# Cross attention and routed experts on one core: counted engine loops written out as straight programs

**Profiler page.** How to read it: one execution, slowest core, us unless ns; L and a number is a source line. 1 busy time by engine, 2 the same in 40 slices (tenths; PEclk the granted TensorE clock), 3 DMA queues, 4 the chain that set the end, 5 groups by cost and what they waited for, 6 DMA issues and landing times.

```text
span 1516.8 us, 24556 instructions
## 1 busy us (share of the span) xinstructions
PE 1395.7 (92%) x6927; PEld 1158.9 (76%) x6927; DVE 1007.9 (66%) x2497; ACT 827.0 (55%) x2317; POOL 233.5 (15%) x251
## 2 busy tenths in 40 slices
PE   4899999999999999999999978999978997999991
PEld 3688888788788787887888856888866885777771
DVE  4677787677677677777778765444343334999983
ACT  4466666566466566565666654211132224889980
POOL 2122222122122221221222210000001111100003
PEclk9999999999999999999999986999978998999995
DMA  7006110110110110110110043444572224661146
GB/s 248 27 25 185 43 40 22 45 45 25 33 45 25 33 45 25 33 45 25 39 44 25 16 155 110 131 128 128 162 261 77 83 90 159 206 217 48 49 140 208
DMA packets 113611, 132.15 MB, mean 87 GB/s; under 512 B 38437, under 2 KB 77973, under 8 KB 112914
## 3 DMA queue, kind: packets, MB, share of 16 engines
q1 hardware_dynamic: 104050, 102.01, 21.7%
q0 software_dynamic: 6320, 23.07, 4.6%
q10 hardware_dynamic: 3168, 6.29, 1.1%
HBM read 90.98 MB, written 40.37 MB: 87 GB/s over the span
## 4 chain that ended last, share of the span: by engine, by line
PE 83%; DVE 6%; issue 4%; ACT 2%; DMA 2%; POOL 1%; ACTq 1%; DVEq 0%; SPq 0%; POOLq 0%
PE score_ps L277 11%; PE score_ps L279 10%; PE score_ps L278 10%; PE k_ps L277 6%; PE pT_ps L1265 6%; PE k_ps L278 6%; PE k_ps L279 6%; PE o_ps L277 4%; PE o_ps L279 4%; PE o_ps L278 4%; PE qv_ps L277 4%; PE qv_ps L278 4%; PE qv_ps L279 4%; PE turn_ps L1363 2%; PE turn_ps L1344 1%
## 5 line engine op out<-in xcount | busy, mean ns | idle before, releaser
L1070 ACT ACTIVATE probs<-probs,small 112x375 f32<-112x375 f32 x256 | 152.8, 599 | 88.5 <-DVE small L1168 88.5
L1164 DVE CUSTOM_DVE_ANT_0 probs<-score_ps,mask_sb 112x375 f32<-112x375 f32 x256 | 134.4, 545 | 77.1 <-PE score_ps L279 76.8
L386 DVE TENSOR_TENSOR chunk_lo<-expert_sb,chunk_hi 128x512 fp32r<-128x512 f32 x252 | 159.9, 687 | 19.8 <-ACT chunk_hi L381 19.6
L1009 POOL TENSOR_TENSOR small<-small,minus_half 112x4 f32<-112x4 f32 x64 | 76.1, 1188 | 567.2 <-DVE small L1178 567.2
L381 ACT CAST chunk_hi<-expert_sb 128x512 fp32r x252 | 145.2, 620 | 29.7 <-PE score_ps L279 11.1
L1102 ACT CAST pT_hi<-pT_ps 125x448 fp32r<-125x448 f32 x192 | 96.8, 539 | 96.8 <-PE pT_ps L1265 95.7
L1233 DVE TENSOR_TENSOR pT_lo<-pT_ps,pT_hi 125x448 fp32r<-125x448 f32 x192 | 113.4, 617 | 22.9 <-ACT pT_hi L1102 14.2
L1265 PEld LDWEIGHTS pT_ps<-ident,probs 112*125 112x125 f32 x768 | 102.4, 195 | 17.6 <-issue 4.9
L277 PE MATMUL score_ps<-kT_hi,qT_hi 128*112 128x376 f32 x256 | 96.7, 378 | 20.2 <-DVE small L1164 20.2
L1265 PE MATMUL pT_ps<-ident,probs 112*125 112x112 f32 x768 | 111.6, 283 | 3.8 <-DVE probs L1193 2.5
L277 PE MATMUL qv_ps<-wq_hi,xT_hi 128*112 128x512 f32 x256 | 106.4, 416 | 0.0
(11 more groups left out here) (195 smaller groups left out, 3554.1 us busy)
## 6 DMA issues: line engine op xcount, KB each, us to landing
attended<-o_sb SPq DMA_DIRECT2D x64, 224.0 KB, 2.4
at_raw<-attended SPq DMA_DIRECT2D x14, 1024.0 KB, 6.0
ctx_raw<-ctxT SPq DMA_DIRECT2D x16, 750.0 KB, 4.4
xs_rows<-zeros SPq DMA_DIRECT2D x1, 5376.0 KB, 22.4
block_in<-xs_rows SPq DMA_DIRECT2D x21, 256.0 KB, 2.8
y_rows<-y_out SPq DMA_DIRECT2D x21, 256.0 KB, 2.0
expert_sb<-expert_gate POOLq DMA_DIRECT2D x5, 1024.0 KB, 6.0
expert_sb<-expert_up POOLq DMA_DIRECT2D x5, 1024.0 KB, 6.0
```

The costliest lines, as they stand in the source:

```text
L386: nc.vector.tensor_tensor(chunk_part[k % RING][1][:], chunk_of(held, k), chunk_part[k % RING][0][:].bitcast(F32), ALU.subtract).then_inc(c ...
L1009: nc.gpsimd.tensor_tensor(q_rs, q_ms, minus_half[0:S, :], ALU.pow).then_inc(q_rsqrt, 1)
L1070: nc.scalar.activation(probs[:, h, :], probs[:, h, :], ACT.Exp, bias=neg_top[:, h:h + 1], accum_out=total[:, h:h + 1]).then_inc(exped, 1)
L1164: nc.vector.tensor_tensor_reduce(probs[:, h, :], score_ps[h % 2][0:S, 0:SE], mask_sb[:], 1.0, LOWEST, ALU.add, ALU.max, top[:, h:h + 1]).t ...
```

**Starting point.**

| | before |
|---|---|
| median of 3 runs | 1514.54 us |
| the profiled execution: its time | 1518.51 us |
| its span | 1516.8 us |
| busy PE, DVE, ACT | 92%, 66%, 55% of the span |
| mean granted clock of TensorE | 0.953 |
| chain that ended last: PE, DVE, issue | 83%, 6%, 4% |
| first probability transposes (L1265) of a batch's slot 0, from the chain, us | 68.25, 120.58, 172.89, 225.33, 283.34, 335.80, 394.89, 447.34, 505.18, 557.66, 616.54, 669.00, 726.87, 779.34, 831.80 |
| "issue" pieces over 1 us in that chain begin at, us | 268.01, 271.05, 378.48, 381.62, 490.00, 493.14, 600.34, 603.30, 711.67, 714.72 |
| router matmuls (L836) of successive tiles, from the chain, us | 957.08, 969.40, 981.70, 994.03, 1006.33 ... |
| instruction queues (q8, q14) | 73 packets, 0.78 MB |
| executed instructions | 24556 |

**Reference program.**

```python
def attention(h, ctx):                      # h: layernorm(x)
    q = rmsnorm((h @ Wq + bq).reshape(b, s, 16, 128).transpose(0, 2, 1, 3), qn_w)
    k = rmsnorm((ctx @ Wk + bk).reshape(b, se, 4, 128).transpose(0, 2, 1, 3), kn_w)
    v = (ctx @ Wv + bv).reshape(b, se, 4, 128).transpose(0, 2, 1, 3)
    k, v = repeat(k, 4, axis=1), repeat(v, 4, axis=1)
    probs = softmax(einsum('bhsd,bhed->bhse', q, k) * 128 ** -0.5 + mask)
    return einsum('bhse,bhed->bhsd', probs, v).transpose(0, 2, 1, 3).reshape(b, s, 2048) @ Wo

def ffn(h):                                 # h: layernorm(x1), as 1792 rows of 512
    logits = h @ router_w
    e, score = argmax(logits), sigmoid(max(logits))
    xs = h * score
    routed = silu(xs @ gate_w[e]) * (xs @ up_w[e]) @ down_w[e]
    shared = silu(h @ shared_gate_w) * (h @ shared_up_w) @ shared_down_w
    return routed + shared

x1 = x + attention(layernorm(x), ctx)
out = x1 + ffn(layernorm(x1))
```

**Patch.**

`run`, which drives the attention, and `steps`, which drives the three stages by tile, no longer open a counted loop on the engine: the Python loop writes every step out, with plain numbers as addresses and wait values. The steps themselves, their order on each engine and their waits stay. What a step asks of the loop (whether an index is a number) now always takes the branch for a number; the slot of an expert in memory, which is read into a register, is read once for each block, where the loop body read it again in each turn.

```diff
         def run(eng, slot, tail):
-            for g in range(NKV):
-                slot(-1, 1, g, False, True)
-            for b in range(2):
+            for b in range(-1, B):
                 for g in range(NKV):
-                    slot(b, b % 2, g, True, True)
-            with eng.Fori(1, B // 2 - 1) as pair:
-                for p in range(2):
-                    for g in range(NKV):
-                        slot(2 * pair + p, p, g, True, True)
-            for b in range(B - 2, B):
-                for g in range(NKV):
-                    slot(b, b % 2, g, True, b < B - 1)
+                    slot(b, b % 2, g, b >= 0, b < B - 1)
             tail()
 
         def steps(eng, n, step):
-            pairs = (n - 2) // 2 if n % 2 == 0 else (n - 3) // 2
-            for i in range(2):
-                step(i, i, i == 0, False)
-            with eng.Fori(1, pairs) as pair:
-                for p in range(2):
-                    step(2 * pair + p, p, False, False)
-            for i in range(2 * pairs, n):
-                step(i, i % 2, False, i == n - 1)
+            for i in range(n):
+                step(i, i % 2, i == 0, i == n - 1)
```

**Predicted.** TensorE was taken to bound the kernel, busy 92% of the span, so only its starving at a loop's turn could be won. Sum: 1514.5 - 29.5 (attention) - 3 (experts) = 1482 us, range 1474 to 1492.

**After the run.** The edit saved 2.4% of the run time.

The written-out kernel takes 1478.79 us (median of 4 runs, 1474.43 to 1479.94) against 1513.39 us before (median of 4): a ratio of 0.9763, 95% interval 0.9736 to 0.9791, so 34.6 us less by the medians. Its profiled execution took 1474.43 us with a span of 1472.7 us; before, 1518.51 us with a span of 1516.8 us.

A forecast was written before the change was run, and what follows sets the result against it.

The forecast's parts named there:

- That the returns of the attention's loop starve TensorE: Attention: at each of five jumps back TensorE has no work for 3.72 us, then its matmuls run at the lower clock.
- The size, 29.5 us: Attention: twelve batches sum to 658.91 us against 629.4 at 52.45 each; all 29.5 us of excess expected back.
- "issue": Attention, around the jump: the profile's word for the vector engine's two stands on the chain, 2.23 and 1.79 us.
- That straight code costs nothing to fetch: All loops: instructions are fetched once for every turn; charged nothing, as the written-out batch kept 52.31 us during the zeros' store.
- The stalls that the prediction priced for the other side: Attention: fetching straight code stalls the vector engine twice in each of twelve batches, costing 72 us, about 1554 us; slower 0.03.
- The experts, 3 us: Experts: matmul waits recur about every second block, as the loop's turns do; seven turns give back 2 to 4 us.
- off TensorE's path: Experts: the reads of expert places that fall away were held not to delay TensorE; no gain was counted for them.
- The eight waits, 3.8 us in all: Experts: TensorE's matmuls wait eight times for a low part, 3.8 us in all, the basis of the 3 us.
- Projection and shared stage, nothing: Projection tiles come every 12.3 us with no irregular one, and the shared stage shows no issue waits: no gain.

**Why the prediction was right, and where a term was off.**

The forecast was 1482 us with a range of 1474 to 1492; the kernel took 1478.79 us against 1513.39 us.

**That the returns of the attention's loop starve TensorE: right, and this is the main cause of the gain.** At each of five returns the vector engine stood still twice, 2.3 and 1.8 us; TensorE, which needed its results, had nothing to do for 3.7 us at the first return and then ran for 3.9 us at a mean granted clock of 0.56. A batch with a return took 57.8 to 59.1 us, others 52.4 to 52.5. With the loop written out on the vector engine alone, and kept on the four others, the kernel took 1485.75 us against 1512.05, and no batch was long: 26 of the 35 us come from that one engine's five returns.

**The size, 29.5 us: right within the scatter.** The same twelve batches took 658.91 us and take 627.69, 31.2 less. The prediction summed the excess of all twelve batches from the chain instead of multiplying one return, and so had the clock's share in it. The 1.7 us beyond it lie in the ordinary batches, which take 52.3 us with every engine written out and 52.46 with the vector engine alone (1.9 us over twelve); why is open.

**What the pause is.** The prediction took it as "issue" and asked no more. It is the loading of code after a jump back. In the kernel before, one packet of 8 KB arrives on an instruction queue in each of the two pauses, and the vector engine goes on 1.1 to 1.5 us after it. Between the first return and the loop's end that queue moves 25 packets, five for each turn of the loop; with the vector engine's attention alone written out it moves 11 in the same part of the program, one for every 127 of the vector engine's instructions. Its loop body has 371 instructions, so a turn needs three or four such packets, and fetches five. With the loops cut into loops of two turns, the batch in which the vector engine goes straight from one loop into the next, through the same register instructions, took 52.44 us; only those with a return were long.

How long the pause is hangs on where the body stands in memory. With the body moved on by 100 instructions, and nothing else changed, the second pause vanished at all five returns and the excess fell from 29.5 to 13.1 us. In the kernel before, the second packet is fetched once the engine executes what came with the first, and that is one vector operation: so it stands again. Moved on, some 30 instructions came with the first packet, and the second was in before they ran out.

The Trainium skill (Runtime: NRT & Kernel Launch, Instruction fetch mechanics) states that prefetch is only sequential and that a taken branch to a page outside the two held ones waits for the page's fetch. The trace agrees: a packet lands in each pause. The same section gives a page as 16 KiB or 256 instructions, two of them held, 512 in all for most engines; an estimate from that figure is that a body of 371 instructions could be held whole. The trace has packets of 8 KB, about 127 instructions, on the queue that serves the vector engine, and the start of the body was fetched anew at every one of the five returns; the measurement decides.

The other engines' returns cost nothing visible, as all batches took 52.46 us with them in place, and their code was not fetched again: the second instruction queue, TensorE's, moved nothing between the first return and the loop's end, and the first moved only what the vector engine's straight code accounts for.

**That straight code costs nothing to fetch: right.** The instruction queues moved 0.78 MB before and 1.37 MB after, and no batch is longer than the 52.3 us that the written-out ones had. The stalls that the prediction priced for the other side, two in each of the twelve batches at 3 us, did not come. The prediction's words that this fetching is "added" were too simple: with only the vector engine's attention written out, one of the two instruction queues moved 36 packets instead of 51 and the other 22 as before, so the vector engine's returns had been fetching more than its longer program does.

**The experts, 3 us: the mis-sized term, and the step under it was wrong.** The prediction laid the excess on the loop's turns, took 3.8 us of TensorE's waits as its size, and held that the reads of expert places were "off TensorE's path". With the three stages by tile written out alone the kernel took 1506.82 against 1512.05 us: 5.2 us; in the two traces of the change, 19 blocks went from 185.63 to 181.50 us. The returns had no part in it: in loops of two turns the blocks at a loop's start were as long as the others, and in the kernel before no packet moved on either instruction queue from the first return of the experts' loops at 1310 us until 1449 us, when they end. The reads had nearly all: put back into the written-out kernel, 16 more on each of two engines and no loop, they made every second block long again (185.50 us for the 19 blocks), and the kernel took 1483.20 us. On the scalar engine alone they brought 3.0 us, 0.19 us for each read. The eight waits, 3.8 us in all, were no measure of it, and the forecast's 3 us fell short of the 4.1 us by which the 19 blocks shrank. A row of waits is too small a measure because it holds only TensorE's idle time: the block from 1369.83 us took 10.04 us with 9.74 busy, where the short one behind it took 9.49 with 9.49, so a good part of the excess stood as "busy" time, of matmuls that ended later.

**Projection and shared stage, nothing: right.** Tiles stay at 12.3 and 9.12 us.

**The rest.** The prediction took off 29.5 + 3 = 32.5 us; the parts measured one by one, 26.3 + 5.2 + 1.9, make 33.4 us, and the whole 34.6, with an interval of 0.9736 to 0.9791 on the ratio. The profiled pair is 44 us apart; 5.9 us of that lie in three stretches of code that was written out before and after (the projection's first tiles, the experts' first block and their last matrix), and ran at a granted clock of 0.89, 0.87 and 0.65 in one trace and of 0.98, 1.00 and 1.00 in the other.

**What to carry to other kernels.**

Where a counted loop has a long body, find the batches or tiles in which it returns and compare their length with the others': the excess, summed over all turns, is what writing out gives, and it is enough to write out the engine whose return stands on the chain (here 26 of the 35 us). Look also whether the queues called "instruction" move packets at every return: where they did here, in the attention, the engine stood; where they did not, in the experts, the loop's return cost nothing. Where the engine that the others wait for has no irregular tile, as in the projection here, writing out gives nothing. Ask of a loop also what its body does again in each turn: a read of a register value on the engine that feeds TensorE was on the path here, where that engine was busy 8.9 us of a block's 9.5.

**What the runs showed of the hardware.**

- After a jump back to a loop body of 371 instructions, the vector engine stood for 2.1 to 2.5 us ahead of its first instruction, and for 1.6 to 1.9 us more ahead of the second where the body stood at one place, and not at all there when it stood 100 instructions further on.
- Code came to the vector engine in packets of 8 KB, one for every 127 of its instructions, and after a jump the engine went on 1.1 to 1.5 us after the packet had landed.
